# A decoder block: the second attention's TensorE program written out, ScalarE's copies swapped, the recurrent attention's order changed

## What was changed

- PE's steps of the second attention are no longer a hardware loop: all 64 are written out. The other engines keep theirs. PE's increment of the semaphore turn is gone.
- ScalarE copies the context of step s-5 ahead of the transposed probabilities of step s-3, not behind them.
- The value and gate product of tiles 2 to 7 is three fp16 products of split operands, not one in fp32. GpSimd splits the operands (YG, WVG).
- GLA's order on PE in an iteration: increments, output from the masked scores, value and gate product, scores of the next tile, output from the state. In the last one the first half's transposes and output product come ahead of the last output from the state, and the spread values last.
- VectorE: the first half's norm stands ahead of the gating and the mask, weight scales and value blocks later.

```diff
--- before.py
+++ after.py
@@ -5,6 +5,8 @@
 
 
 from contextlib import ExitStack
+
+import itertools
 
 import numpy as np
 
@@ -215,6 +217,8 @@
             ST = gla("ST", [P, 4, DV])
             OB = gla("OB", [P, NT, DV])
             SQ = QX[:, 0:NT // 2, :, :].rearrange("p t h c -> p (t h c)").rearrange("p (t d) -> p t d", d=DV)
+            YG = held.enter_context(nc.sbuf_tensor("YG", [P, 2, TOK - 2 * P], F16))
+            WVG = held.enter_context(nc.sbuf_tensor("WVG", [P, 2, 2 * DV], F16))
             SS = gla("SS", [P, NT * GH])
             SL = gla("SL", [P, NT * GH])
             SR = gla("SR", [P, NT * GH])
@@ -313,7 +317,7 @@
         ZP = sb("ZP", [P, 2, TOK], F16)
         HT = sb("HT", [P, FB, TOK])
 
-        names = """ld_x ld_cs ld_a ld_b ld_c ld_d bias_dma dve_c act_c qx_ready qx_pool konst_ready
+        names = """ld_x ld_cs ld_a ld_b ld_c ld_d bias_dma dve_c act_c qx_ready vg_split konst_ready
             ln_var ln_rstd ln_y ln_tp ln_yt x_done
             qk_mm gk_mm h1_ready rc_ready u_ready l_ready g_ready e_ready kp_ready qs_ready kp_tp kpt_ready vg_mm vg_ready
             a_mm am_ready kv_mm st_ready o_mm ob_ready sq_ready sr_ready og_ready ot_mm ot_ready go_mm
@@ -411,6 +415,20 @@
             gp.memset(konst[:, 4:5], 1.0 / SUMS).then_inc(sm["konst_ready"], 1)
 
 
+            def split_gla(dst, w, n):
+                gp.tensor_tensor(dst[:, 0, :], w, ones[:, 0:1].to_broadcast([P, n]), ALU.mult).then_inc(sm["vg_split"], 1)
+                at = next(parts)
+                pool.wait_ge(sm["vg_split"], at)
+                gp.tensor_tensor(dst[:, 1, :], w, dst[:, 0, :], ALU.subtract).then_inc(sm["vg_split"], 1)
+
+            parts = itertools.count(1, 2)
+            pool.wait_ge(sm["ld_a"], 48)
+            pool.wait_ge(sm["ln_y"], 2)
+            split_gla(WVG, wA[:, WA["vg"]:WA["vg"] + 2 * DV], 2 * DV)
+            for g, (a, b) in enumerate(((2 * P, S), (S, TOK))):
+                pool.wait_ge(sm["ln_yt"], g + 1)
+                split_gla(YG[:, :, a - 2 * P:b - 2 * P], YT[:, a:b], b - a)
+
             pool.wait_ge(sm["ld_b"], 64)
             o = wA[:, WA["o"]:WA["o"] + 2 * P]
             gp.tensor_tensor(o, o, rmsc[:, :].to_broadcast([P, 2 * P]), ALU.mult).then_inc(sm["ow_ready"], 1)
@@ -420,16 +438,14 @@
             pool.wait_ge(sm["qs_ready"], 1)
             for h in range(GH // 2, GH):
                 r = slice(GK * h, GK * h + GK)
-                if h == GH - 1:
-                    pool.wait_ge(sm["qx_pool"], 1)
-                gp.tensor_copy(QX[r, 0:TG, h, :], QS[r, 0:S].rearrange("p (t c) -> p t c", c=P)).then_inc(sm["qx_ready" if h == GH - 1 else "qx_pool"], 1)
+                gp.tensor_copy(QX[r, 0:TG, h, :], QS[r, 0:S].rearrange("p (t c) -> p t c", c=P)).then_inc(sm["qx_ready"], 1)
             pool.wait_ge(sm["qs_ready"], 2)
             for h in range(GH):
                 r = slice(GK * h, GK * h + GK)
 
-                pool.wait_ge(sm["qx_ready"], GH - 1 + h)
+                pool.wait_ge(sm["qx_ready"], GH + h)
                 gp.tensor_copy(QX[r, TG:NT, h, :], QS[r, S:TOK].rearrange("p (t c) -> p t c", c=P)).then_inc(sm["qx_ready"], 1)
-            pool.wait_ge(sm["qx_ready"], 2 * GH - 1)
+            pool.wait_ge(sm["qx_ready"], 2 * GH)
 
             def expand_keys(part):
 
@@ -888,17 +904,17 @@
                 if on(s, 2, last):
                     exponential(0)
                     exponential(1)
+                if on(s, 5, last) and act_takes_raw(s):
+                    r = s - 5
+                    act.wait_ge(sm["tpv_mm"], n - 4)
+                    act.wait_ge(sm["ctt_ready"], n - 4)
+                    sc.copy(RAW[:, r % RING, :], bank[6][:, 0:2 * P]).then_inc(sm["raw_ready"], 1)
                 if on(s, 3, last):
                     r = s - 3
                     act.wait_ge(sm["tt_mm"], (n - 3) * 2 + 1)
                     if s >= 5:
                         act.wait_ge(sm["tpv_mm"], n - 4)
                     sc.copy(probs_t(r)[:, 0, :], bank[4][:, :]).then_inc(sm["pta_ready"], 1)
-                if on(s, 5, last) and act_takes_raw(s):
-                    r = s - 5
-                    act.wait_ge(sm["tpv_mm"], n - 4)
-                    act.wait_ge(sm["ctt_ready"], n - 4)
-                    sc.copy(RAW[:, r % RING, :], bank[6][:, 0:2 * P]).then_inc(sm["raw_ready"], 1)
                 job = t5_job(s, last)
                 if job:
                     j, u, ahead = job
@@ -1043,7 +1059,7 @@
 
             def gla_a(i):
 
-                pe.wait_ge(sm["qx_ready"], GH * (i // TG + 1) - 1)
+                pe.wait_ge(sm["qx_ready"], GH * (i // TG + 1))
                 pe.wait_ge(sm["kp_ready"], min(i, 1) + 1)
                 if i >= 2:
                     pe.wait_ge(sm["am_ready"], i - 1)
@@ -1068,29 +1084,34 @@
                     mm(bank[2 + r][:, 0:DV], KPT[CH * r:CH * r + CH, i, :], V[CH * r:CH * r + CH, i, :],
                        start=True, stop=True).then_inc(sm["kv_mm"], 1)
 
-            def gla_o(i):
+            def gla_inside(i):
+
                 pe.wait_ge(sm["kpt_ready"], min(i, 1) + 1)
                 pe.wait_ge(sm["am_ready"], i + 1)
                 if i >= 2:
                     pe.wait_ge(sm["ob_ready"], i - 1)
-                o = bank[4 + i % 2]
-                firsts = 2 * i % CB == 0
                 for h in range(GH):
-                    ins = mm(o[:, GV * h:GV * h + GV], AM[:, i % 2, h, :], V[:, i, GV * h:GV * h + GV],
-                             start=(h == 0), stop=False, skip_group_check=True)
+                    mm(bank[4 + i % 2][:, GV * h:GV * h + GV], AM[:, i % 2, h, :], V[:, i, GV * h:GV * h + GV],
+                       start=(h == 0), stop=False, skip_group_check=True)
+
+            def gla_before(i):
+
                 for r in range(2):
                     c = 2 * i + r
                     if c % CB == 0:
                         continue
                     pe.wait_ge(sm["st_ready"], c // CB * (CB - 1) + c % CB)
-                    ins = mm(o[CH * r:CH * r + CH, 0:DV], QP[:, CH * c:CH * c + CH], ST[:, c % 4, :],
+                    ins = mm(bank[4 + i % 2][CH * r:CH * r + CH, 0:DV], QP[:, CH * c:CH * c + CH], ST[:, c % 4, :],
                              start=False, stop=True, skip_group_check=True)
                 ins.then_inc(sm["o_mm"], 1)
 
             def gla_vg(t):
 
                 pe.wait_ge(sm["vg_ready"], gate_at(t - 2))
-                mm(bank[6 + t % 2][:, :], YT[:, P * t:P * t + P], wA_("vg", 2 * DV), start=True, stop=True).then_inc(sm["vg_mm"], 1)
+                pe.wait_ge(sm["vg_split"], 4 if t < TG else 6)
+                for k, (x_part, w_part) in enumerate(PRODUCTS):
+                    ins = mm(bank[6 + t % 2][:, :], YG[:, x_part, P * (t - 2):P * (t - 1)], WVG[:, w_part, :], start=(k == 0), stop=(k == 2))
+                ins.then_inc(sm["vg_mm"], 1)
 
             def gla_t(g):
 
@@ -1121,19 +1142,21 @@
 
             gla_a(0)
             keep_busy(5, 2)
-            for i in range(NT):
+            for i in range(NT - 1):
                 gla_kv(i)
-                if i + 1 < NT:
-                    gla_a(i + 1)
-                if i == NT - 1:
-                    gla_t(0)
-                    spread_values()
-                    gla_out(0)
-                gla_o(i)
+                gla_inside(i)
                 if i == 0:
                     keys_t(1)
                 if i + 2 < NT:
                     gla_vg(i + 2)
+                gla_a(i + 1)
+                gla_before(i)
+            gla_kv(NT - 1)
+            gla_t(0)
+            gla_inside(NT - 1)
+            gla_out(0)
+            gla_before(NT - 1)
+            spread_values()
 
             def queries(g):
 
@@ -1178,7 +1201,7 @@
                              PT[0:n, i % 2, c, P * j:P * j + P], start=(c == 0), stop=(c == 2))
                 return ins
 
-            keep_busy(3, 8)
+            keep_busy(3, 4)
             norm_half(1, Y, 0)
             queries(0)
             gla_t(1)
@@ -1414,7 +1437,6 @@
                     if s >= 4 and h == 0:
                         pe.wait_ge(sm["pta_ready"], n - 3)
                         pe.wait_ge(sm["ptb_ready"], n - 3)
-                    pe.sem_inc(sm["turn"], 1)
                     for kt in range(TG):
                         c = TD * (TG * h + kt)
                         for half in range(2):
@@ -1505,7 +1527,11 @@
                                      start=(kt == 0), stop=(kt == TG - 1))
                     ins.then_inc(sm["tpv_mm"], 1)
 
-            t5_steps(pe, t5_step)
+            for s in range(LAG):
+                t5_step(0, s, s, False)
+            for i in range(PAIRS // 2):
+                for s in range(LAG, LAG + BODY):
+                    t5_step(i, i * BODY + s, s, i == PAIRS // 2 - 1)
 
 
             def maxima_t(g):
@@ -1802,20 +1828,20 @@
             keys_out(1)
             for i in range(NT):
                 gla_state(i)
+                if i == NT - 2:
```

(13 more changed lines are left out.)

## The program it belongs to

```
x = x + gla(layernorm(x))              # gated linear attention, 4 heads, 2 x 512 tokens of 128 
x = x + cross_attention(layernorm(x), ctx_1024)
x = x + ffn(layernorm(x))              # small attention, then 8 experts, top 2
x = x + attention(layernorm(x))        # 16 heads of 64, with position bias
x = x + fusion(layernorm(x), ctx_1024)
x = x + quantised_ffn(layernorm(x))

# gla: v, gate = x @ Wv, x @ Wg
S = jnp.exp(gt)[:, None] * S + kt[:, None] * vt[None, :]     # state, o = qt @ S
o = o * rsqrt(mean(o * o) + EPS) * rms_w
o = o.reshape(b, t, DV) * silu(x @ Wg);  return o @ Wo

# attention
scores = einsum('bhqd,bhkd->bhqk', q, k) + position_bias
attn = softmax(scores);  out = einsum('bhqk,bhkd->bhqd', attn, v);  return out @ wo
```

## Baseline

| | |
|---|---|
| median of 3 runs | 467.98 us (467.89 to 471.2) |
| profiled execution | 467.08 us, span 465.2 us |
| PE busy | 410.9 us (88%) |
| DVE busy | 348.2 us (75%) |
| ACT busy | 293.5 us (63%) |
| POOL busy | 213.0 us (46%) |
| granted TensorE clock, mean | 0.981 |
| share of the chain that ended last | PE 59%, DVE 17%, no releaser ("issue") 8%, ACT 7% |

### One profiled run, no edit

One profiled execution on the slowest core, in us unless ns is written; L12 is line 12 of the kernel. 1 busy time (PEld: TensorE's weight loads), 2 busy tenths in 40 slices (PEclk: granted clock), 3 DMA queues, 4 the chain that ended last, 5 costly groups with the idle time before them and its releaser, 6 DMA issues.

```text
span 465.2 us, 14460 instructions
## 1 busy us (share of the span) xinstructions
PE 410.9 (88%) x5150; PEld 298.9 (64%) x5150; DVE 348.2 (75%) x944; ACT 293.5 (63%) x720; POOL 213.0 (46%) x552
## 2 busy tenths in 40 slices
PE   8999887996799998589999799969999997889877
PEld 6555555765667777257666467657676665777746
DVE  3797759785769989788778488866777886357786
ACT  3753535874378884398888588866888885322450
POOL 5160011560223558137776468665686786430200
PEclk9999899999999999999999899998999999998999
DMA  7399946500001131000000000000000000000001
GB/s 222 73 98 100 98 49 200 159 8 0 1 2 36 45 92 35 1 1 20 5 18 4 4 18 17 4 4 3 3 3 1 4 2 1 4 2 1 0 1 45
DMA packets 15641, 16.13 MB, mean 35 GB/s; under 512 B 1348, under 2 KB 12859, under 8 KB 15579
## 3 DMA queue, kind: packets, MB, share of 16 engines
q1 hardware_dynamic: 15579, 15.24, 16.1%
HBM read 10.52 MB, written 4.72 MB: 33 GB/s over the span
## 4 chain that ended last, share of the span: by engine, by line
PE 59%; DVE 17%; issue 8%; ACT 7%; POOL 6%; DMA 1%; POOLq 0%; ACTq 0%; DVEq 0%; SPq 0%
PE bank L1504 9%; PE bank L1455 8%; PE bank L1422 6%; PE bank L976 4%; PE bank L1290 4%; PE bank L1277 3%; PE bank L1371 3%; PE bank L1177 2%; PE bank L1496 2%; PE bank L1387 2%; ACT YT L901 2%; POOL CTW L553 1%; DVE Y L1668 1%; PE bank L1079 1%; PE bank L1093 1%
## 5 line engine op out<-in xcount | busy, mean ns | idle before, releaser
L882 ACT ACTIVATE SN<-SN,nmx 128x512 f32<-128x512 f32 x128 | 91.4, 718 | 0.0
L2036 DVE CUSTOM_DVE_ANT_0 SN<-bank,strip 128x512 f32<-128x512 f32 x128 | 82.7, 683 | 0.1
L1455 PE MATMUL bank<-TK,TQ 64*128 64x512 f16 x384 | 53.4, 384 | 9.3 <-issue 6.7
L1422 PEld LDWEIGHTS bank<-cs,SN 64*128 64x128 f32 x1024 | 42.6, 141 | 12.6 <-issue 0.9
L553 POOL TENSOR_TENSOR CTW<-YT 128x128 f32<-128x128 f32 x64 | 29.5, 461 | 42.8 <-ACT YT L901 40.3
L1422 PE MATMUL bank<-cs,SN 64*128 64x64 f32 x1024 | 43.0, 225 | 0.0
L896 ACT COPY PTO<-bank 128x512 f32<-128x512 f32 x32 | 18.7, 585 | 31.0 <-PE bank L1422 31.0
L1504 PE MATMUL bank<-Z,TV 128*64 128x128 f32 x512 | 34.3, 276 | 0.0
L981 PE MATMUL bank<-ones 128*128 128x128 f32 x228 | 33.3, 303 | 1.0 <-POOL konst L401 1.0
L1504 PE MATMUL bank<-PTO,TV 128*64 128x128 f32 x512 | 34.0, 275 | 0.0
L981 PEld LDWEIGHTS bank<-ones 128*128 128x128 f32 x228 | 31.2, 216 | 3.9 <-issue 2.5
(11 more groups left out here) (327 smaller groups left out, 970.9 us busy)
## 6 DMA issues: line engine op xcount, KB each, us to landing
bias_rows<-biasr SPq DMA_DIRECT2D x1, 4096.0 KB, 45.2
band<-bias_rows SPq DMA_DIRECT2D x1, 3072.0 KB, 11.4
wqkv<-in_twqkv SPq DMA_DIRECT2D x8, 192.0 KB, 2.7
w1s<-in_w SPq DMA_DIRECT2D x8, 128.0 KB, 2.1
w2s<-in_w SPq DMA_DIRECT2D x8, 128.0 KB, 2.3
wB<-in_wb SPq DMA_DIRECT2D x1, 753.0 KB, 6.2
wA<-in_wa SPq DMA_DIRECT2D x1, 520.0 KB, 5.0
X<-in_x SPq DMA_DIRECT2D x2, 256.0 KB, 3.3
```

The source lines that it names most:

```text
L882: sc.activation(p, p, ACT.Exp, bias=nmx[:, r % RING, h:h + 1], scale=-1.0, accum_out=psm[:, r % RING, h:h + 1]).then_inc(sm["exp_ready"], 1)
L1422: ins = nc.tensor.transpose(bank[4 + half][:, c:c + TD], SN[q, r % RING, h, P * kt:P * kt + P], ident[q, q])
L1455: ins = mm(bank[2 * (s % 2) + h][:, :], TQ[u][r, q_part, S * b + P * qt:S * b + P * qt + P], TK[u][r, k_part, S * b:S * b + S], start=(k = ...
L2036: vv.tensor_tensor_reduce(out=SN[:, r1 % RING, h, :], in0=bank[2 * (r1 % 2) + h][:, :], in1=strip[u1][:, h, c1:c1 + S], scale=-1.0, scalar ...
```

## Timing with the edit

The kernel now needs 6.3% less time.

The changed kernel takes 439.92 us (438.19 to 440.88, 4 executions), the kernel before 469.27 us on the same chip: the ratio is 0.9368, with a 95% interval of 0.9316 to 0.942. The profiled execution took 440.88 us, its span is 438.8 us.

The account below looks back on a forecast made before the run. TensorE was taken to bound both places where the change acts; 468 less 5 (recurrent attention), 12 (context copy) and 4 (loop edges) gave 447 us, 8 times in 10 between 441 and 455.

Parts of the forecast that it names:

- The recurrent attention: TensorE, never idle in an iteration of 3.9 us, saves 5 us in sum: 2 plus 4 minus 1.
- the fp16 product: Recurrent attention's value/gate product, 1.12 us in fp32, about 0.83 us in three fp16 parts; six give back some 2 us.
- the new order: Recurrent attention: spread products no longer delay the residual, first half normed one iteration earlier, before the last mask: 4 us.
- the value blocks: Behind the recurrent loop they now stand ahead of the second query part: a loss of 1 us.
- The back edges: Second attention's loop on TensorE: two edges removed, 2 us gained for each, 4 us together.
- ScalarE's copy: Second attention: context copied while ScalarE waits for the transposes, 0.37 us less in 32 of 64 steps, about 12 us.
- The way to a slower kernel: TensorE's straight-line stream, some 3 bodies longer, fetched too slowly: 10 us lost per body, about 477 us; called improbable.
- GpSimd's splits: Recurrent attention: the new splits fall into GpSimd's idle time before the queries; no cost counted.

## Review

### Why the prediction was wrong

It had the direction, the three places and the size of the first of them, and forecast 21 us less where 29.4 were measured. The missing 8 us lie in the second attention: 16 us were forecast there, 24.3 measured (the stretch between the first score product and the quantising of the fusion's result fell from 253.1 to 228.8 us). The main cause of the whole outcome: TensorE hardly waits any more in the second attention. From 194 to 340 us it is busy for 145.3 of 146.0 us, where it was for 131.2 before, and the time is now its own work. By the starts of the products with the values, compared between the kernels with one part changed at a time, 14.0 us came from the copy's new order, 9.0 us from the two back edges and 2.4 us from shorter waits outside them; 1.0 us was lost again by a fall of the clock ahead of them.

- **The recurrent attention: 5 us forecast, 5.3 us measured** with this part alone (464.42 us; ratio 0.9887). The sum is met better than its parts. Of 2 us for the fp16 product 2.1 came, since with the fp32 product back the residual comes 2.11 us later; of 4 us for the new order 3.2, since the residual comes 5.35 us earlier in all; and the 1 us counted against the gain for the value blocks was not tried by itself. So some luck is in the 5 us. In the whole changed kernel's profile only 3.0 us arrive at the second attention: the granted clock stood at 0.50, the lower of its two levels, between 64 and 68 us. The prediction had not thought of that. It differs from execution to execution: the changed kernel with a longer filler ran from 436.3 us at a mean granted clock of 0.992 to 441.2 us at 0.977.
- **The back edges: 2 us each forecast, 4.1 to 5.1 us each measured.** The step that failed is "the other engines keep their loops, and their edges were hidden under TensorE's; so I count 2 us for each edge, not 4". With TensorE's loop put back the kernel takes 8.5 us more; with one edge in place of two the stretch is 4.1 us longer than in the changed kernel; and with TensorE's loop as the only one left the stretch is as long as with all loops (237.0 and 237.3 us). In the changed kernel the other three still loop, and four steps across an edge take the same 11.49 us as elsewhere. There was nothing to come out from behind TensorE's edge.
- **ScalarE's copy: 12 us forecast; 15.8 us by the times with TensorE in its loop, 12.6 us with its steps written out, 14.0 us by the traces in the second case.** The term was mis-sized, and the step that failed is that it priced all 32 steps alike, by two ordinary ones: 0.46 us each, cut to 0.37 us "because ScalarE then has hardly any idle time in such a step". For the 28 ordinary steps 0.37 us was near: they gave 0.44 us each in the loop and 0.34 us written out. The last four gave 4.5 us together. In them the output product of a finished tile hangs on the copy through GpSimd's splits, and TensorE waited 0.95 us for the copy in a step; from the 58th to the last product with the values the time fell from 27.4 to 22.95 us. The reason for the cut was wrong as well. ScalarE has indeed no idle time in such a step (its copy YT from 251.87 us is followed by the next at 252.19 without a gap), but the chain there is TensorE's alone: a busy engine was taken for a bound although its results came in time. That 0.37 us was near was luck.
- **A term that was missing.** Writing TensorE's steps out also shortens the waits themselves: 0.04 us from ScalarE's copy to the product in place of 0.13 us, and 12.16 us for four steps in place of 12.37. With TensorE's steps written out and nothing else changed the kernel took 457.48 us, 11.4 us less than before: 9.0 us for the edges and 2.4 us for this. The term overlaps with the copy's, which takes the same wait away: that is why the copy's order is worth more with the loop than without. Together they make 24 us in either order (8.5 and 15.8, or 11.4 and 12.6).
- **The way to a slower kernel**, a straight-line stream that is not fetched fast enough, did not show: idle time with no releaser ahead of the score product fell from 6.7 us to none.
- **GpSimd's splits** were rightly counted as free: the first scores of the recurrent attention start at 24.36 us, 24.54 us before. **The increment of turn**, which the prediction left out, shows no cost: put back, the kernel takes 439.12 us, and the stretch is 228.85 us against 228.78.

Open stays what brings the clock down between 60 and 80 us. A longer filler did not prevent it (440.15 us, clock 0.63 from 64 to 68 us), and 22 more filler products in TensorE's waits made a slower kernel (444.26 us against 437.62 us without them). With the weight scales back in the loop the residual came 3.2 us later and the time was the same (440.31 us), with no fall of the clock between 60 and 80 us in its profile; that a gain ahead of such a fall is worth less than it is long fits, and is not shown by itself.

The lowest median was that of the kernel with the steps of all four engines written out: 437.62 us, 0.9334 of the kernel before, against 0.9368 for the change as it is; with the increment of turn put back the ratio was 0.9321. The intervals overlap, so none of the three is shown to be the fastest.

### What to carry to other kernels

Read a back edge's price from the spacing of the same product in consecutive steps, across the edge and elsewhere: it holds the gap and the slow groups behind it (7.8 us for a step of 3.5 us, so 4.3 us here, where the row's gap was 3.2 us and its part behind the last releaser 1.6 us). Then take it whole, unless a row shows another engine's stop behind it. Where one engine does two copies in turn, put first the one whose input is already there; and don't discount the gain for a busy engine before you have checked that someone waits for what it does last. Price the steps at the end of a pipeline by themselves, where more hangs on the same result: here four of 32 copies made 4.5 of 14.0 us.

### What the runs showed of the hardware

A back edge of TensorE's loop over 16 steps left it idle for 3.1 to 3.6 us, at each of nine edges in five kernels. The Trainium skill, Advanced Engine Details and Errata, Control Flow Timing, has about 51 ns for a branch and 108 ns for a compare with a branch; the idle time in the traces is some thirty times that, so it is not the time of the branch itself. At an edge the instruction packets of TensorE's queue crowd: three of 16 KB from 249 to 255 us with the loop, one without, and in the whole kernel 46 with two edges, 44 with one and 40 or 41 with none. TensorE's expert loop in the same program, whose body is only the products of two experts, goes round without such a gap (from expert to expert 5.27 us, as from 152.76 to 158.03 us in the changed kernel). Its back edge, at about 152.6 us, falls into a stretch from 147 to 171 us in which this queue brings nothing. These counts show that the long body is brought in anew and the short one not; no run here varied the length of the body, and how much of the idle time is the fetch is not shown. The loops of ScalarE, VectorE and GpSimd cost the steps nothing beside TensorE.

Behind eight of the nine edges the granted clock then fell to 0.50, the lower of the two levels, for about 3 us, and the groups ran slow (1.42 us for a group of 0.77 us). Behind the ninth, after 3.11 us of idle time, it stayed at 1.00 and the groups ran at their usual speed. The same code ran in both cases, so the slow groups are the clock and not the fetch.

Waits of the loop body released 0.13 us after their event, the same waits written out 0.04 us after it: so in the kernel before, whose last 16 steps are written out, and between it and the kernel with all of TensorE's steps written out.
